# Cross attention of a decoder layer: unrolled turns, three tiles in flight, keys of two batches prepared together

**Profile.** The page is one execution under the profiler, slowest core; times in us unless marked ns, Lnnn a source line. Parts: engine busy times, 40 slices in busy tenths (PEclk is TensorE's granted clock), DMA queues, the critical chain, the costliest instruction groups (busy, mean ns, idle before and its releaser), DMA issues. The chain is left out here.

```text
span 1301.3 us, 30775 instructions
## 1 busy us (share of the span) xinstructions
PE 825.2 (63%) x11018; PEld 609.5 (47%) x11018; DVE 898.3 (69%) x1914; ACT 563.0 (43%) x1070; POOL 487.5 (37%) x453
## 2 busy tenths in 40 slices
PE   3995660155653599948603467887787536889891
PEld 2554440144542356637502345555555525666670
DVE  6446769879987536543398658999989575555555
ACT  4564430066766743324503333434434513444443
POOL 0224438712000104225583022222222446777771
PEclk9996555579985599969856578999999557999996
DMA  7110000022210366520000020000000101111117
GB/s 205 55 64 17 0 1 0 0 94 81 101 50 25 139 217 228 179 71 0 1 0 0 20 110 1 0 0 0 0 1 0 50 17 29 52 51 52 51 52 204
DMA packets 63649, 72.19 MB, mean 55 GB/s; under 512 B 7192, under 2 KB 52272, under 8 KB 63072
## 3 DMA queue, kind: packets, MB, share of 16 engines
q1 hardware_dynamic: 59040, 61.98, 14.6%
q0 software_dynamic: 4544, 9.32, 2.5%
HBM read 43.36 MB, written 13.24 MB: 43 GB/s over the span
## 5 line engine op out<-in xcount | busy, mean ns | idle before, releaser
L1861 POOL TENSOR_TENSOR xes<-xes,xrs 128x1024 f32<-128x1024 f32 x33 | 62.7, 1901 | 191.7 <-DVE xrs L1946 191.7
L2278 ACT ACTIVATE fh<-ff 128x512 f32<-128x512 f32 x71 | 42.4, 597 | 105.2 <-PE ff L80 103.0
L2239 POOL DMA_INDIRECT ff_y<-fys,fto_row x71 | 76.7, 1080 | 25.6 <-issue 18.9
L1898 ACT ACTIVATE xpt<-xturned 128x1024 f16<-128x1024 f32 x32 | 32.8, 1024 | 121.9 <-PE xturned L2039 121.9
L2226 POOL DMA_INDIRECT fxg<-ff_rows,ffrom_row x71 | 69.2, 975 | 25.7 <-issue 20.7
L2437 DVE COPY fys<-ff 128x128 f32<-128x128 f32 x71 | 20.7, 291 | 72.3 <-PE ff L2528 72.3
L2039 PE MATMUL xturned<-ident,xes 128*128 128x128 f32 x256 | 36.9, 290 | 51.3 <-POOL xes L1861 51.2
L78 PE MATMUL ff<-fxb,expert_w 128*128 128x128 f16 x284 | 65.1, 229 | 0.0
L80 PE MATMUL ff<-fxb,expert_w 128*128 128x128 f16 x284 | 65.1, 229 | 0.0
L2512 PE MATMUL ff<-fone_hot,fb1h 128*128 x284 | 63.5, 224 | 1.0
L79 PE MATMUL ff<-fxb,expert_w 128*128 128x128 f16 x284 | 62.9, 221 | 0.0
(11 more groups left out here) (493 smaller groups left out, 3717.2 us busy)
## 6 DMA issues: line engine op xcount, KB each, us to landing
toep<-fir_rows SPq DMA_DIRECT2D x32, 646.0 KB, 3.9
expert_halves<-expert_half SPq DMA_DIRECT2D x8, 512.0 KB, 2.6
s_vb<-vb SPq DMA_DIRECT2D x16, 256.0 KB, 2.3
s_ak<-ak SPq DMA_DIRECT2D x16, 256.0 KB, 2.3
wide_ak<-arena SPq DMA_DIRECT2D x16, 256.0 KB, 2.3
expert_w<-expert_halves SPq DMA_DIRECT2D x4, 1024.0 KB, 8.9
arena<-ff_y SPq DMA_DIRECT2D x8, 512.0 KB, 7.2
x_tok<-in_x SPq DMA_DIRECT2D x4, 512.0 KB, 4.8
```

The costliest lines, as they stand in the source:

```text
L1861: nc.gpsimd.tensor_tensor(p, p, rs[:, k].unsqueeze(2).to_broadcast([P, XH, SKV]), ALU.mult).then_inc(p_ready, 1)
L2239: nc.gpsimd.indirect_dma_start(y_store.ap(), bass.IndirectOffsetOnAxis(to_row[:, b:b + 1], axis=0), ys[:, b % YBUF], None).then_inc(scatte ...
```

**Timings so far.**

| what | value |
|---|---|
| time, median of 3 executions | 1302.78 us (1302.56 to 1303.23) |
| profiled execution: its time, its span | 1303.09 us, 1301.3 us |
| mean granted TensorE clock of the span | 0.803 |
| VectorE (DVE) busy over the span | 898.3 us, 69% |
| TensorE (PE) busy over the span | 825.2 us, 63% |
| ScalarE (ACT) busy | 563.0 us, 43% |
| GpSimd (POOL) busy | 487.5 us, 37% |

**Task.**

```python
def _L0_xattn_ref(x, cond, w_q, w_k, w_v, w_out, b_out):
    q = (x @ w_q).reshape(B, SQ, N_HEADS, D_HEAD)
    k = (cond @ w_k).reshape(B, SKV, N_HEADS, D_HEAD)
    v = (cond @ w_v).reshape(B, SKV, N_HEADS, D_HEAD)
    attn = jnp.einsum('bqhd,bkhd->bhqk', q, k) * scale
    attn = jax.nn.softmax(attn, axis=-1)
    out = jnp.einsum('bhqk,bkhd->bqhd', attn, v).reshape(B, SQ, N_HEADS * D_HEAD)
    return out @ w_out + b_out
```

**Patch.** The loop is unrolled. The steps of a turn are given to the engines so that a turn takes steps of different tiles: the sum of tile i + 1, the maximum and subtraction of tile i + 2, the addition of tile i - 1, and the low half of tile i. The buffers `es`, `mx` and `rs` have three places instead of two. Keys are prepared for two batches at once, eight heads at a time (24 products with 128 columns in place of 48 with 64); the number of prepared matrices to a tile stays one. The copy to `xct_now`, the padding tile and its clearing fall away.

```diff
+    DEEP = 3
...
-        ct = sb("xct", [DC, 2, B + 2, SKV], F16)
-        ct_now = sb("xct_now", [DC, 2, SKV], F16)
-        a16 = sb("xa16", [P, 2, 2, XW], F16)
+        ct = sb("xct", [DC, 2, B, SKV], F16)
+        a16 = sb("xa16", [P, 2, 2, 2, XW], F16)
         vw16 = sb("xvw16", [P, 2, 2, PAIRS * D], F16)
-        es = sb("xes", [P, 2, XW], F32)
-        mx = sb("xmx", [P, 2, XH], F32)
-        rs = sb("xrs", [P, 2, XH], F32)
+        es = sb("xes", [P, DEEP, XW], F32)
+        mx = sb("xmx", [P, DEEP, XH], F32)
+        rs = sb("xrs", [P, DEEP, XH], F32)
...
-        def destination(j):
-
-            return a16[:, (j + 3) // 2 % 2] if j % 2 else vw16[:, (j // 2 + 1) % 2]
+        prepare_at = {}
+        for m in range(B // 2):
+            prepare_at[4 * m - 7] = ("keys", m, 0)
+            prepare_at[4 * m - 5] = ("keys", m, 1)
+            prepare_at[4 * m - 2] = ("values", 2 * m, 0)
+            prepare_at[4 * m] = ("values", 2 * m + 1, 0)
+        TURNS = sorted(set(prepare_at) | set(range(-3, TILES)))
+        count_of = {i: n + 1 for n, i in enumerate(sorted(prepare_at))}
+        keys_count = lambda tile: count_of[4 * (tile // 4) - 5]
+        values_count = lambda tile: count_of[tile // 4 * 4 - 2 + 2 * (tile // 2 % 2)]
+        heads = lambda y, k: y[:, k % DEEP].rearrange("p (h n) -> p h n", n=SKV)
+
+        def prepared_halves(i):
+            kind, m, half = prepare_at[i]
+            return a16[:, m % 2, half] if kind == "keys" else vw16[:, m % 2]
...
-            def normalise(count, k):
-                pool.wait_ge(recip_ready, count)
-                p = es[:, k].rearrange("p (h n) -> p h n", n=SKV)
-                nc.gpsimd.tensor_tensor(p, p, rs[:, k].unsqueeze(2).to_broadcast([P, XH, SKV]),
+            for i in range(TILES):
+                pool.wait_ge(recip_ready, i + 1)
+                nc.gpsimd.tensor_tensor(heads(es, i), heads(es, i),
+                                        rs[:, i % DEEP].unsqueeze(2).to_broadcast([P, XH, SKV]),
                                         ALU.mult).then_inc(p_ready, 1)
-
-            normalise(1, 0)
-            with pool.Fori(0, TILES // 4) as i:
-                for j in range(4):
-                    normalise(i * 4 + j + 2, (j + 1) % 2)
...
-            prepared(1, a16[:, 0, 0])
-            prepared(2, vw16[:, 0, 0])
-            prepared(3, a16[:, 1, 0])
-            exponent(1, 0)
-            with act.Fori(0, TILES // 4) as i:
-                for j in range(4):
-                    act.wait_ge(pt_ready, i * 4 + j + 1)
+            for i in TURNS:
+                if i >= 0:
+                    act.wait_ge(pt_ready, i + 1)
                     nc.scalar.activation(pt16[:, 0], turned[:], ACT.Copy).then_inc(pt_hi, 1)
-                    exponent(i * 4 + j + 2, (j + 1) % 2)
-                    prepared(i * 4 + j + 4, destination(j)[:, 0])
+                if -2 <= i < TILES - 2:
+                    act.wait_ge(shifted, i + 3)
+                    nc.scalar.activation(es[:, (i + 2) % DEEP], es[:, (i + 2) % DEEP], ACT.Exp, scale=XD ** -0.5 / WS
+                                         ).then_inc(e_ready, 1)
+                if i in prepare_at:
+                    act.wait_ge(prep_ready, count_of[i])
+                    nc.scalar.activation(prepared_halves(i)[:, 0], prep[:], ACT.Copy).then_inc(prep_hi, 1)
...
-            def shift(count, k):
-                s = score[k][:].rearrange("p (h n) -> p h n", n=SKV)
-                dve.wait_ge(scores_ready, count)
-                step(nc.vector.tensor_reduce(mx[:, k], s, AX.X, ALU.max))
-                step.settle()
-                nc.vector.tensor_tensor(es[:, k].rearrange("p (h n) -> p h n", n=SKV), s,
-                                        mx[:, k].unsqueeze(2).to_broadcast([P, XH, SKV]),
-                                        ALU.subtract).then_inc(shifted, 1)
-
-            def total(count, k):
-                dve.wait_ge(e_ready, count)
-                step(nc.vector.tensor_reduce(mx[:, k], es[:, k].rearrange("p (h n) -> p h n", n=SKV), AX.X, ALU.add))
-                step.settle()
-                nc.vector.reciprocal(rs[:, k], mx[:, k]).then_inc(recip_ready, 1)
-
-            def copy_ctx(b):
-                nc.vector.tensor_copy(ct_now[:], ct[:, :, b, :]).then_inc(ctx_copied, 1)
-
-            dve.wait_ge(w_low, 5)
-            copy_ctx(0)
-            prepared(1, a16[:, 0, 0], a16[:, 0, 1])
-            prepared(2, vw16[:, 0, 0], vw16[:, 0, 1])
-            copy_ctx(1)
-            prepared(3, a16[:, 1, 0], a16[:, 1, 1])
-            shift(1, 0)
-            total(1, 0)
+
+            def add(i):
+                dve.wait_ge(pv_ready, i + 1)
+                nc.vector.scalar_tensor_tensor(out=g.x[:, i, :], in0=score[i % 2][:, 0:D], scalar=1 / WS,
+                                               in1=g.x[:, i, :], op0=ALU.mult, op1=ALU.add).then_inc(added, 1)
+
             dve.wait_ge(bias_added, 4)
-            dve.wait_ge(pad_clear, 3)
-            with step.loop(TILES // 4, 8) as i:
-                for j in range(4):
-                    if j % 2:
-                        copy_ctx(i * 2 + (j + 1) // 2 + 1)
-                    shift(i * 4 + j + 2, (j + 1) % 2)
-                    dve.wait_ge(pt_hi, i * 4 + j + 1)
+            for i in TURNS:
+                if -1 <= i < TILES - 1:
+                    k = (i + 1) % DEEP
+                    dve.wait_ge(e_ready, i + 2)
+                    step(nc.vector.tensor_reduce(mx[:, k], heads(es, k), AX.X, ALU.add))
+                    step.settle()
+                    nc.vector.reciprocal(rs[:, k], mx[:, k]).then_inc(recip_ready, 1)
+                if -2 <= i < TILES - 2:
+                    k = (i + 2) % DEEP
+                    s = score[i % 2][:].rearrange("p (h n) -> p h n", n=SKV)
+                    dve.wait_ge(scores_ready, i + 3)
+                    step(nc.vector.tensor_reduce(mx[:, k], s, AX.X, ALU.max))
+                    step.settle()
+                    nc.vector.tensor_tensor(heads(es, k), s, mx[:, k].unsqueeze(2).to_broadcast([P, XH, SKV]),
+                                            ALU.subtract).then_inc(shifted, 1)
+                if i >= 1:
+                    add(i - 1)
+                if i >= 0:
+                    dve.wait_ge(pt_hi, i + 1)
                     nc.vector.tensor_tensor(pt16[:, 1], turned[:], pt16[:, 0], ALU.subtract).then_inc(pt_lo, 1)
-                    total(i * 4 + j + 2, (j + 1) % 2)
-                    dst = destination(j)
-                    prepared(i * 4 + j + 4, dst[:, 0], dst[:, 1])
-                    dve.wait_ge(pv_ready, i * 4 + j + 1)
-                    xs = g.x[:, i * 4 + j, :]
-                    nc.vector.scalar_tensor_tensor(out=xs, in0=score[(j + 1) % 2][:, 0:D], scalar=1 / WS, in1=xs,
-                                                   op0=ALU.mult, op1=ALU.add).then_inc(added, 1)
-            dve.wait_ge(added, TILES + 1)
+                if i in prepare_at:
+                    halves = prepared_halves(i)
+                    dve.wait_ge(prep_hi, count_of[i])
+                    nc.vector.tensor_tensor(halves[:, 1], prep[:], halves[:, 0], ALU.subtract).then_inc(prep_lo, 1)
+            add(TILES - 1)
+            dve.wait_ge(added, TILES)
...
-            def prepare_a(count, b):
-                pe.wait_ge(prep_lo, count)
-                for n in range(XH):
-                    last = product3(prep[:, n * SKV:n * SKV + SKV], [g16[:, a, n % 2, n // 2, :] for a in range(2)],
-                                    [ct[:, a, b, :] for a in range(2)], True, True, pe=nc.tensor)
+            def prepare(i):
+                kind, m, half = prepare_at[i]
+                if count_of[i] > 1:
+                    pe.wait_ge(prep_lo, count_of[i] - 1)
+                if kind == "keys":
+                    for n in range(PAIRS):
+                        h = half * PAIRS + n
+                        out = prep[:, n * 2 * SKV:(n + 1) * 2 * SKV]
+                        both = [ct[:, a, 2 * m:2 * m + 2].rearrange("p b k -> p (b k)") for a in range(2)]
+                        last = product3(out, [g16[:, a, h % 2, h // 2, :] for a in range(2)], both, True, True,
+                                        pe=nc.tensor, skip_group_check=True)
+                else:
+                    for e in range(2):
+                        for n in range(2):
+                            cols = slice(n * 512, n * 512 + 512)
+                            last = product3(prep[SKV * e:SKV * e + SKV, cols], [ct[:, a, m, :] for a in range(2)],
+                                            [r16[:, a, e].rearrange("p j d -> p (j d)")[:, cols] for a in range(2)],
+                                            True, True, pe=nc.tensor, skip_group_check=True)
                 last.then_inc(prep_ready, 1)
-            def prepare_vw(count, copied):
-                pe.wait_ge(prep_lo, count)
-                pe.wait_ge(ctx_copied, copied)
-                for e in range(2):
```

(103 more changed lines are left out.)

**Outcome.** About level: a run takes 0.24% more time than it did.

| | before | after |
|---|---|---|
| time, median of 15 executions each | 1303.23 us (1300.96 to 1305.21) | 1306.66 us (1304.83 to 1308.12) |
| profiled execution: its time, its span | 1303.09 us, 1301.3 us | 1304.83 us, 1302.7 us |
| DVE busy in the span | 898.3 us | 882.6 us |
| mean granted TensorE clock | 0.803 | 0.791 |

The ratio after to before is 1.0024, 95% interval 1.0016 to 1.0032: a little slower, where 1280 us had been forecast. VectorE has 15.7 us less to do, and the time did not follow.

The account below looks back on a forecast made before the run. VectorE was taken to bound the 32 cross attention turns: 31 x (7.16 - 6.35) = 25 us gained, plus 5 for padding, less 4 at the start and 3 at the end, -23 us, about 1280 us (1272 to 1291 in 8 of 10 cases).

Parts of the forecast that it names:

- What bounds the stage: VectorE: In the 32 cross attention turns, VectorE sets the time; TensorE needs 5.71 us of a turn, then waits.
- The step that failed: In the changed turns, VectorE's inputs are finished earlier, so its 0.56 us wait goes and its 6.35 us of steps remain.
- The mean turn of 7.16 us before: Cross attention before: first and last turn's transposes start 221.9 us apart; falling to 6.35 us over 31 turns gives 25 us.
- the context copy: On VectorE in every second turn before the change: takes 0.71 us, which the change removes.
- VectorE's own 6.35 us a turn: One turn without a context copy: 6.91 us, less 0.56 us of waiting, leaves 6.35 us of VectorE's steps.
- The later start: Ahead of the turns: first transposes come some 4 us later, since more matrices are prepared before them.
- The end: After the turns: dropping the padding tile's steps gains 5 us; the last two tiles, with nothing to overlap, lose 3 us.
- The strongest way to the other side: In ten turns, half-clock TensorE takes 11.4 us each: 42 us lost, 18 gained elsewhere, about 1327 us; any slower outcome 0.03.

**Why the prediction was wrong.**

- **What bounds the stage: VectorE.** Not in the kernel as changed. With two instructions of ScalarE swapped VectorE ran 6.21 us a turn without a wait up to 948 us, and the kernel took 1281.94 us. That this is near the forecast of 1280 is partly luck: the forecast had 6.35 us for all 31 turns and a gain at the end, and there the steady turns were shorter, the last six longer, and the end gained nothing to speak of.
- **The step that failed: "each step of VectorE then asks for something that another engine finished earlier in the turn or in the turn before".** From this the forecast had it that all waiting would go and a turn would take VectorE's own 6.35 us. One step breaks it: the low half of the prepared matrix asks for ScalarE's high half. The matrix itself is ready in time, but ScalarE takes its instructions in order, and the exponent of tile i + 2 stands ahead and waits for VectorE's subtraction of this same turn. So total and reciprocal (1.41 us, 895.21 to 896.62), maximum and subtraction (2.34, to 898.96), exponent and high half on ScalarE with their hand-overs (2.12, to 901.08) and the low half (1.14, to 902.22) follow one another: 7.01 us. VectorE fills only 1.41 of the 2.12 us with its addition and the transposed tile's low half; the other 0.71 us is the wait. **This order is the main cause that the expected gain did not come: putting the high half ahead of the exponent, with nothing else changed, brought 1306.66 down to 1281.94 us.**
- **The mean turn of 7.16 us before, as the thing to gain from.** Mis-sized. The steady turn before was 6.95 us (13.91 for two); the mean held the slow first turn (7.70 us) and two slow stretches that cost about 2 us each. Nor did the context copy, 0.71 us in every second turn, count in full: another ring of 6.86 us (sum and reciprocal on VectorE, multiplication on GpSimd, transposes, high half, low half) lay right beneath it. With the copy alone moved to GpSimd two turns went from 13.91 to 13.72 us, and a wait of 0.5 us appeared in the turns that had held the copy. So the change traded a turn of 6.95 us for one of 7.01.
- **VectorE's own 6.35 us a turn.** Nearly right: 6.21 us when nothing was waited for. The reading of 6.35 counted the subtraction with its whole 1.22 us, since a wait followed it; where nothing is waited for, the next step starts 1.14 us after it (897.63 to 898.77 with ScalarE's order swapped). That is 0.08 of the 0.14 us.
- **The later start, put at 4 us.** 7.3 us, for two reasons. Five prepared matrices, one after another through one PSUM buffer, lie ahead of the first transposed low half, where three did: 5.7 us. And ahead of them one step of VectorE, the low half of the output weights, took 2.25 us instead of 1.21, which made the joining of the weights 2 us longer; the forecast had no such term, and its cause is open. With two of the five matrices left out the kernel took 1299.38 us, 0.9976 of the kernel before; there the matrices gave 4.6 us back, and the step of the output weights was at 1.21 us again. The later start is what turns "no gain" into 0.24% slower.
- **The end, put at 5 us gained from the padding tile and 3 us lost.** No such gain is seen: from the last low half to the last addition it is 4.06 us against 3.71, and each of the last two turns took 6.82 us, almost what a full turn takes, though much of VectorE's work is gone from them. TensorE's granted clock was 0.50 from 1000 to 1014 us, where before it was 1.00 to the end of the stage, and VectorE waited up to 2.8 us for its products. That the missing padding work let the clock fall was not tested.
- **The strongest way to the other side: TensorE at half clock in ten turns, and 1327 us.** It did not decide. From 900 to 930 us after the change the granted clock was 0.85 on the mean, and the low halves stayed 7.01 us apart, as they did from 840 to 900 us at 1.00:

```profile
840.00:870.00 30.00, 22.43 (x248) 16.73 (x245) 26.83 (x32) 13.00 (x13) 8.86 (x5) 1.00 0.01 1
...
900.00:930.00 30.00, 26.27 (x232) 19.00 (x230) 26.19 (x30) 13.02 (x14) 7.60 (x4) 0.85 0.01 1
...
1000.00:1014.00 14.00, 8.84 (x64) 7.77 (x62) 3.30 (x5) 2.05 (x2) 0.53 (x1) 0.50 0.00 1
```

These are stretches of the changed kernel: busy us (and instructions) of TensorE's products and weight loads, VectorE, ScalarE and GpSimd, then the granted clock. Once VectorE's wait was gone there was less room for it: with ScalarE's order swapped the last six turns took 6.4 to 7.0 us instead of 6.21 at a mean clock of 0.83, about 3 us in all.

A wait of 0.71 us that comes back in nearly every turn is what the Trainium skill, "Perfetto Trace Analysis", section "Identifying Performance Opportunities" (Optimization Strategy), calls a consistent bubble; it says that this can mean too little SBUF or PSUM for the next tile. In this case it did not: three places instead of two had just been given, and the bubble went when two instructions of ScalarE changed places. The same section's other advice, to follow the gap to the semaphore and to the instruction that sets it, does lead there, if one goes on to ask what that instruction stood behind.

**What to carry to other kernels.**

When a loop is spread over more tiles, check each engine's order as well as the data: an instruction whose inputs are long there still waits behind the one ahead of it in its engine. For every step of the bottleneck engine write down its producer and what the producer's engine does just before it; if that waits for a step of this same turn, the pieces add up to a ring, and the longest ring, not the busiest engine's work, is the turn. A mean turn taken from first to last start also holds the slow ends and disturbed turns, so take the steady one, and price each stage that is made deeper by what must be done before its first turn. An experiment on one part can move another: compare the stretches that the edit should have left alone.

**What the runs showed of the hardware.**

In the changed kernel's last turns, with no more matrices to prepare, TensorE was granted the lower of its two levels, 1.2 GHz (0.50 from 1000 to 1014 us), and it also fell to it for some microseconds inside the changed kernel's full turns: products of 128 columns, 0.055 us apart at 896 us, were 0.107 us apart at 901 us. The Trainium skill, "TensorE: Matmul & The Clock Gate", section "Wait — 56ns, not 53.3ns?", gives 55.6 and 106.7 ns for the two levels, and the trace agrees. What was not expected is how differently this counts. In the changed kernel's turns of 7.01 us it cost nothing. In the kernel before two such stretches cost about 2 us each; TensorE's transposes lay there on a ring only 0.1 us shorter than the turn, which would explain it, though no run tested that. With ScalarE's order swapped the last six turns lost about 3 us.
